# Experts' gathers issued two tiles further ahead, and projected rows written one step earlier, in a vision tower on one core

## The diff under test

In `tokens`, `put` goes from nine steps behind the load to eight, and from behind the reload to ahead of it. `fetch_rows` stays behind the reload and moves with `put` by one step. The loop is one step shorter. In `experts`, the ungated call issues five gathers ahead of its loop instead of three, and then gather t+5 beside scatter t instead of gather t+3. The ring still has four buffers, so gather t+5 waits until tile t+1 has been turned. The gated call stays as it was.

```diff
-            for t in range(steps + 9):
+            for t in range(steps + 8):
                 if live(t - 6):
                     store(t - 6)
                 if live(t):
                     load(t)
+                if live(t - 8):
+                    put(t - 8)
                 if live(t - 6):
                     reload(t - 6)
-                if live(t - 9):
-                    put(t - 9)
-                    if t - 9 in needs:
-                        fetch_rows(needs.index(t - 9))
+                if live(t - 8) and t - 8 in needs:
+                    fetch_rows(needs.index(t - 8))
             fetch_rows(PIECES - 1)
```

```diff
-                for t in range(RING - 1):
+                ahead = RING - 1 if gated else RING + 1
+                for t in range(ahead):
                     gather(t)
                 for t in range(ntiles):
-                    gather(t + RING - 1)
+                    gather(t + ahead)
                     scatter(t)
```

## The computation

```python
t = _performer(t, *a2)                        # (32, 256, 64)
t = t.transpose(0, 2, 1).reshape(B, C, s, s)  # 16 x 16
t = _unfold(t, 3, 2, 1)                       # (32, 64, 576)
return t @ proj_w + proj_b                    # (32, 64, 192), a class token is put ahead: 65 rows an image
```

```python
for e in range(E):                            # layer 0
    he = jax.nn.gelu(t @ w1[e].T + b1[e], approximate=False)
    ye = he @ w2[e].T + b2[e]
    out = out + cw[:, e:e + 1] * ye
```

## Baseline

| | |
|---|---|
| time, median of 3 runs | 1942.61 us (1941.56 to 1943.94) |
| the profiled execution | 1938.14 us, of which its span, first to last instruction, 1936.4 us |
| TensorE matmul busy | 1599.9 us, 83% of the span |
| VectorE, ScalarE, GpSimd busy | 1082.5, 815.2, 737.2 us |
| second mixer block | about 427 us to 728 us of the span |
| ungated experts, tiles | about 1139 us to 1350 us |
| mean granted TensorE clock | 0.904 of full |

### Its profile

How to read it: one execution, slowest core, us unless ns; L and a number is a source line. 1 busy time by engine, 2 the same in 40 slices (tenths; PEclk the granted TensorE clock), 3 DMA queues, 4 the chain that set the end, 5 groups by cost and what they waited for, 6 DMA issues and landing times. The chain is left out here.

```text
span 1936.4 us, 35003 instructions
## 1 busy us (share of the span) xinstructions
PE 1599.9 (83%) x11224; PEld 1225.9 (63%) x11225; DVE 1082.5 (56%) x3241; ACT 815.2 (42%) x1641; POOL 737.2 (38%) x680
## 2 busy tenths in 40 slices
PE   3889999959999948887987889997399477768897
PEld 2667777747888834775676778886277233357454
DVE  2688888856766534387276612322710599952332
ACT  0567777724555512372254523332255433224221
POOL 2556767622222205142433013442200299930232
PEclk9989999979999978796978779999599799967999
DMA  3244343323334222000000634442600666625331
GB/s 63 45 95 82 72 81 73 76 63 101 111 108 116 58 59 62 2 2 13 1 2 9 166 125 149 163 163 78 139 1 0 174 156 166 155 62 151 108 94 43
DMA packets 219150, 163.90 MB, mean 85 GB/s; under 512 B 115754, under 2 KB 198696, under 8 KB 218526
## 3 DMA queue, kind: packets, MB, share of 16 engines
q1 hardware_dynamic: 206135, 146.94, 28.8%
q0 software_dynamic: 6528, 14.19, 2.6%
q10 hardware_dynamic: 6374, 1.33, 0.4%
HBM read 106.05 MB, written 32.35 MB: 71 GB/s over the span
## 5 line engine op out<-in xcount | busy, mean ns | idle before, releaser
L2156 POOL TENSOR_TENSOR ssm_scan_prod<-ssm_scan_S,ssm_crep 128x1056 f32<-128x1056 f32 x48 | 159.4, 3320 | 144.9 <-DVE ssm_scan_S L2173 144.9
L1279 PE MATMUL a_psum<-a2w_W,a_hT 128*128 128x256 f32 (+1 forms) x640 | 149.1, 380 | 5.4 <-DVE a_z L1071 4.5
L755 PE MATMUL a_psum<-a_W,a_hT 126*128 126x256 f32 x512 | 134.7, 396 | 0.0
L1279 PEld LDWEIGHTS a_psum<-a2w_W,a_hT 128*128 128x128 f32 (+1 forms) x640 | 118.6, 190 | 20.6 <-issue 6.5
L2197 PE MATMUL ssm_scan_psum<-ssm_ST,ssm_EW 112*128 112x512 f32 (+1 forms) x288 | 103.5, 497 | 23.2 <-PEq L1908 20.4
L2812 ACT ACTIVATE moe_tiles_GT<-moe_tiles_psum,moe_tiles_mine 128x128 f32<-128x128 f32 x240 | 66.2, 375 | 125.8 <-PE moe_tiles_psum L2763 125.8
L2173 DVE TENSOR_TENSOR_SCAN ssm_scan_S<-ssm_scan_X,ssm_scan_psum 128x1056 f32<-128x1056 f32 x48 | 113.0, 2354 | 4.3
L755 PEld LDWEIGHTS a_psum<-a_W,a_hT 126*128 126x128 f32 x512 | 90.5, 192 | 30.3 <-issue 21.6
L2197 PEld LDWEIGHTS ssm_scan_psum<-ssm_ST,ssm_EW 112*128 112x128 f32 x288 | 51.3, 192 | 90.0 <-issue 67.9
L543 POOL TENSOR_TENSOR a_rstd<-a_rstd,a_mhalf 128x8 f32<-128x8 f32 x64 | 105.1, 1642 | 5.0
L2185 ACT ACTIVATE ssm_scan_psum<-ssm_scan_psum 128x1056 f32<-128x1056 f32 x48 | 49.7, 1035 | 119.7 <-PE ssm_scan_psum L2197 119.7
(11 more groups left out here) (654 smaller groups left out, 4057.6 us busy)
## 6 DMA issues: line engine op xcount, KB each, us to landing
ssm_scan_grep<-gains SPq DMA_DIRECT2D x48, 528.0 KB, 4.7
moe_tiles_mine<-moe_W SPq DMA_DIRECT2D x40, 579.0 KB, 3.1
a2w_X<-t SPq DMA_DIRECT2D x192, 96.0 KB
t<-a_O SPq DMA_DIRECT2D x128, 64.0 KB
xrows<-in_x SPq DMA_DIRECT2D x30, 192.0 KB
glu_tiles_mine<-glu_W1r SPq DMA_DIRECT2D x24, 234.5 KB, 2.9
a_X<-xrows SPq DMA_DIRECT2D x60, 91.9 KB, 3.0
a_PX<-t SPq DMA_DIRECT2D x96, 48.0 KB
```

Source lines behind the costliest of these rows:

```text
L755: last = nc.tensor.matmul(KQ[q][:, j, :], hT[0:MAIN, q, PARTS * j:PARTS * j + PARTS], W[0:MAIN, :], start=False, stop=True)
L1279: last = nc.tensor.matmul(KQ[:, j, :], hT[i % 2][0:rows, k, PARTS * j:PARTS * j + PARTS], W[0:rows, k, :], start=(k == 0), stop=(k == 4))
L2156: nc.gpsimd.tensor_tensor(prod[n % 2][:], S[n % 2][:], crep[:, cols], ALU.mult).then_inc(s_prod, 1)
```

## On the chip

The kernel now needs 1.1% less time.

The changed kernel takes 1921.24 us, the median of 9 runs (1918.16 to 1931.26), against 1942.61 us of the kernel before, the median of 9 (1936.09 to 1950.88): 21.4 us less. The ratio is 0.9892, with a 95% interval of 0.9871 to 0.9913, or 17 to 25 us. The profiled execution has a span of 1917.5 us, 18.9 less.

The account below looks back on a forecast made before the run. Stages run in turn: experts' steps lose 0.4 us to late gathered rows, and the mixer's late puts stall VectorE and TensorE. Gains 13.9 + 2.0 + 6.4 = 22.3 us, 1942.61 to 1920.3, range 1915 to 1928.

Parts of the forecast that it names:

- Experts, 13.9: Ungated experts: gathers further ahead bring 36 steps from 4.98 to 4.59 us each, gain 13.9 us (12.8 to 14.6).
- Rival (1): Experts: another wait replaces the gathered rows', steps fall only to 4.77, gain 7.5, time 1926.7 us; chance 0.10.
- Mixer, middle, 2.0: Mixer's steady part: late turns of pairs 4, 6 and 7 no longer wait for puts, gain 2.0 us (-0.4 to 2.5).
- Mixer, end, 6.4: Mixer from step 16 on: earlier puts and fetch shorten the chain, gain 6.4 us (5.2 to 7.9).
- (a): Mixer's end: put 10 is out before reload 12, copy 12 doesn't wait, turn of pair 13 comes 2.7 us earlier.
- (d): Mixer's end: put 13, now ahead of reload 15, waits for copy 13; costs 0.5 us, reload lands by 706.3.
- (e): Mixer's end: copy 14 no longer waits for put 12; turn of 15 due by the reload, 5.5 us earlier.
- (b): Mixer's end: fetch 2 moves from ahead of store 14 to behind reload 12; reload 14 starts at about 691.5.
- A sign of being wrong: Mixer's end: reload 15 issued later than about 699, once the middle's 2.0 us is off, would show the forecast wrong.
- Rival (2): Mixer's end held elsewhere: put 13's wait cancels put 12's early landing, only (a) kept; 1924.7 us; chance 0.06.
- Rival (3): Experts: gather t+5 stands at its buffer in the ring of four, lead as before; 1934.2 us; chance 0.03.
- Rival (4): Mixer: reload's reads queue behind the put's write, 2.9 us a pair over 14 pairs, time 1960; chance 0.02.

Follow-up runs that it names:

- e1: Kernel before with only the ungated experts' gathers two tiles further ahead, mixer as before; ratio 0.9912, 1931.37 us against 1947.07.
- e3: Kernel before with the ungated experts' gathers one tile further ahead instead of two, mixer as before; ratio 0.9920.
- e4: Kernel before with four buffers for the projected rows instead of two, order of puts and gathers as before; ratio 0.9969.
- e5: Changed kernel with the put behind the reload, still one step sooner; one profile only, turn 1 to copy 15 199.7 us.
- e6: Changed kernel with the fetches at their old step, fetch 2 ahead of store 14 again; one profile only, turn 14 to turn 15 6.4 us.
- e7: Changed kernel with eight gathers ahead of the experts' loop instead of five, ring still of four; ratio 0.9909.
- e9: As e8 without the 80 fillers behind the last product, and ScalarE issues three of the last reload's six transfers; ratio 0.9882.
- e2: Kernel before with only the put a step sooner and ahead of the reload, gathers as before; ratio 0.9977, 1943.79 us against 1947.07.
- e8: Changed kernel with extra identity turns filling TensorE's idle places at the mixer's end, 80 behind the last product; ratio 0.9887.

## Looking back

### Why the prediction was right, and where it was off

The time came out 0.9 us above the forecast (1921.2 against 1920.3), 21.4 us gained of 22.3, and the sum was right by its terms in the main but not in each. The mechanisms of the two large parts held; that the total came this near is in part luck, since the interval is 8 us wide and the terms missed to both sides, by 0.6 and 0.3 us in one direction and by 2.3 in the other.

- *Experts, 13.9.* Measured 14.5 for the 36 steps (e1: 14.5), inside 12.8 to 14.6. The floor of 4.57, taken from one step between two late ones, was the true one; the 0.02 that I added for caution was not needed. Rival (1), another wait in the rows' place, did not come: 4.57 in each of the nine profiles with gathers further ahead.
- *Which part of the lead mattered.* The text had a tile landing "two steps, over 9 us" ahead. In the change the gather behind the scatter at 1205.60 is issued at 1206.89 and is for the turn at 1218.28, so by the median it lands 8.8 us ahead. e3 shows that one step would have done. Gathers 4 and 5, which were to wait for turns 0 and 1, did not wait. Not an error of the sum, but the reason was larger than the need.
- *The estimate by the page.* DMA: Bandwidth & Descriptors, section Anatomy of one DMA, in the Trainium skill, gave an estimate of 2.2 us for a gather. The landing of 2.6 by the median and 5.8 at worst, measured on the changed kernel too, decides against it here.
- *Mixer, middle, 2.0.* Measured 2.3 in the first pair of profiles and in e4, e5, e6, e7 and e9, 1.9 in e2, and 1.4 and 1.5 in the two slowest of the changed kind against the same 127.5. The reading of the late turns was right: copies 3, 5 and 6 are those that waited for a put. The reload's 0.6 cost nothing here, and e5 shows it by having the same landmarks without it. The mechanism is shown by e4.
- *Mixer, end, 6.4.* This is the term that was mis-sized: turn 10 to copy 15 took 62.75 us and takes 58.64, 4.1 less, below my 5.2. Three pieces make up the missing 2.3. Step (a) gave 1.7 and not 2.7: copy 12 no longer waits for a put, but for product 12, which took 2.88 us where I had counted on the 1.89 of before. Steps (d) and (e) gave 2.4 and not 2.8: they name only the reload as what turn 15 waits for, but copy 14 is due together with it. A turn, a product and a copy at half clock take 5.75 us (turn 15 at 711.77 to copy 15 at 717.52 before), and with the hand-over that is the 6.4 measured from turn 14 to turn 15; the forecast had 6.0. And the 0.9 for a faster product 15 did not come, it took 3.54 us before and after. The reload landed by 2.3 us after its last issue; the forecast's 2.0 stood in no row. Step (b) was harmless but worth nothing: e6 puts the fetch back and nothing changes.
- *A sign of being wrong came.* Reload 15 was to be issued no later than about 699 by the old times. It was issued at 704.26, which is 699.4 once the 4.9 us of the first stretch are off, because turn 13 had gained 1.0 us less. Turn 15 comes 6.4 us earlier behind turn 1, not 7.5.
- *The clock.* I let TensorE: Matmul & The Clock Gate, section Part 1, in the Trainium skill, carry the upper end: shorter stalls may keep the full rate. The rows do not bear that out. The change took the long stalls away (3.33 and 5.31 us, now none over 1.12 between turn 12 and the last turn), TensorE is busy 19.5 us of the 25 from 691 to 716, against 13.7 (in part because the same products take longer), and the granted clock is 0.50 throughout where it had been 1.00 for 6.5 us. That the change brings the half clock is not shown: e3, with the mixer of before, has it for products 12, 13 and 14 as well. What is shown is that half clock at products 12 and 14 costs time only where the puts are early, because no late put hides it there, and that fillers in the remaining gaps (e8, e9) held the full clock.
- *Slips in the sums.* Rival (2) keeps step (a), which is 2.7, but takes off 2.0; its time would be 1924.0. In (c) 2.7 earlier is 696.0, not 695.8. In the sum of the end 5.5 and half of 1.5 make 6.2, not 6.4. None of them changes an answer.
- *Rival (2), the end held elsewhere,* did not come as told: steps (d) and (e) gave 2.4 us where it had them at nothing, and e5, without put 13 ahead of the reload, has the same 6.4 us. But the end was short of its forecast, by the products at half clock. *Rival (3)* is ruled out by the 4.57. *Rival (4), slower,* by e5 and by the turns of the middle, which wait 0.15 us.
- *The sum against the profiled execution.* It forecast a span of 1914.1 and got 1917.5. The stretch before turn 1, which was 4.9 us longer in this profile, is more than the difference; the medians, over nine runs each, came out nearer.

### What to carry to other kernels

A buffer that is just in time can cost more than its waits say: 14.1 us of waits were recorded, 5.8 of them the first tile's, and 14.5 came back, so measure the step from one start to the next and compare it with a step that had nothing to wait for. When a ring has a consumer far ahead of the engine that issues its loads, ask what stands in front of the load in that engine's list (here a scatter that waits for the end of the pipeline) before adding buffers; one step more of lead was enough, and no buffer was added. In the drain of a pipeline, where stages are thin, look for the second limit right behind the first: here it stood at the same 6.4 us, and 4.1 of a forecast 6.4 us came. Work that a wait had covered comes onto the path when the wait goes, so price it at the slowest that the rows have for it: a product here takes 1.89 or 3.57 us, by the clock.

### What the runs showed of the hardware that I had not expected

Short stalls did not keep the full clock. In the first profile of the change no stall between turn 12 and turn 15 is over 1.12 us, and the granted clock is 0.50 from 691 us to the end of the mixer, with products of ten matmuls at 3.54 to 3.57 us instead of 1.86 to 1.89. The kernel before, with stalls of 3.33 and 5.31 us, had 1.00 for 6.5 us in between; but e3, with the same mixer, had it neither there nor for product 12, so the level at a given place is not fixed by the program. With small turns of the identity in the gaps of 0.5 to 0.9 us it stayed at full level through products 13 and 14, until a stall of 3.55 us (e8) or 4.04 us (e9).
